# Loading a message-passing kernel's ring tiles in groups of four chunks, and dropping implied waits

## The edit

`loc_dram` and `keep_dram` are laid out so that four chunks' rows are contiguous for each destination partition. Places, keep masks and end places are loaded by one DMA each for four chunks (half of the ring), under one semaphore for the half; the terms still take two DMAs a chunk. The half is loaded when all four of its chunks have been picked. The attributes are loaded and copied into `feat` for two chunks at a time. Waits that another wait of the same engine implies are gone, `end_hot_ready` among them, and `best_done` is counted only once, at the end.

```diff
+FOUR = RING // 2
...
-    loc_dram = nc.dram_tensor("loc_rows", (C, CE), BF16, kind="Internal").ap()
-    keep_dram = nc.dram_tensor("keep_rows", (C, CE), BF16, kind="Internal").ap()
+    loc_dram = nc.dram_tensor("loc_rows", (2, C, ANY), BF16, kind="Internal").ap()
+    keep_dram = nc.dram_tensor("keep_rows", (Q, C, 2 * P), BF16, kind="Internal").ap()
...
-        s_attr = [sem(f"attr_in{r}") for r in range(AHEAD)]
+        s_attr = [sem(f"attr_in{n}") for n in range(AHEAD // 2)]
         s_idx = [sem(f"idx_in{n}") for n in range(2)]
-        s_aux = [sem(f"aux_in{r}") for r in range(RING)]
+        s_aux = [sem(f"aux_in{n}") for n in range(2)]
...
-        AUX = 16 * 5
+        AUX = 16 * (3 + 2 * FOUR)
...
-            def load_aux(s, slot):
-                first = sp.value_load(firsts[0:1, bass.ds(s, 1)], min_val=0, max_val=N - 1)
-                sp.dma_start(loc_ring[:, slot, :],
-                             loc_dram[bass.ds(s, 1), :].rearrange("a (r e) -> (a r) e", r=2).unsqueeze(1)
-                             .broadcast_to([2, WIN, ANY])).then_inc(s_aux[slot], 16)
-                for b in range(2):
-                    sp.dma_start(term_ring[HID * b:HID * b + HID, slot, HID * b:HID * b + HID],
-                                 term_dram[bass.ds(first, WIN), :]).then_inc(s_aux[slot], 16)
-                sp.dma_start(keep_ring[:, slot, :],
-                             keep_dram[bass.ds(s, 1), :].rearrange("a (q c) -> (a q) c", q=Q).unsqueeze(1)
-                             .broadcast_to([Q, D, 2 * P])).then_inc(s_aux[slot], 16)
-                sp.dma_start(end_ring[:, slot, :], end_dram[bass.ds(s, 1), :].rearrange("a (p k) -> (a p) k", p=P)
-                             ).then_inc(s_aux[slot], 16)
+            def load_aux(s, half, count):
+
+
+                lo = FOUR * half
+                hi = lo + count
+                sp.dma_start(loc_ring[:, lo:hi, :].rearrange("p c e -> p (c e)"),
+                             loc_dram[:, bass.ds(s, count), :].rearrange("r c e -> r (c e)").unsqueeze(1)
+                             .broadcast_to([2, WIN, count * ANY])).then_inc(s_aux[half], 16)
+                for slot in range(FOUR):
+                    first = sp.value_load(firsts[0:1, bass.ds(s + min(slot, count - 1), 1)], min_val=0, max_val=N - 1)
+                    for b in range(2):
+                        sp.dma_start(term_ring[HID * b:HID * b + HID, lo + slot, HID * b:HID * b + HID],
+                                     term_dram[bass.ds(first, WIN), :]).then_inc(s_aux[half], 16)
+                sp.dma_start(keep_ring[:, lo:hi, :].rearrange("p c n -> p (c n)"),
+                             keep_dram[:, bass.ds(s, count), :].rearrange("q c n -> q (c n)").unsqueeze(1)
+                             .broadcast_to([Q, D, count * 2 * P])).then_inc(s_aux[half], 16)
+                sp.dma_start(end_ring[:, lo:hi, :],
+                             end_dram[bass.ds(s, count), :].rearrange("c (p k) -> p c k", p=P)
+                             ).then_inc(s_aux[half], 16)
...
-                sp.dma_start(keep_dram[b * P:b * P + r, :],
-                             keep_stage[0:r, b % 2, :, :].rearrange("p q c -> p (q c)")).then_inc(s_staged_out[b % 2], 16)
+                sp.dma_start(keep_dram[:, b * P:b * P + r, :].rearrange("q r c -> r q c"),
+                             keep_stage[0:r, b % 2, :, :]).then_inc(s_staged_out[b % 2], 16)
                 sp.wait_ge(S["end_staged"], b + 1)
                 sp.dma_start(end_dram[b * P:b * P + r, :], end_stage[0:r, b % 2, :]).then_inc(s_staged_out[b % 2], 16)
                 sp.wait_ge(S["loc_staged"], b + 1)
-                sp.dma_start(loc_dram[b * P:b * P + r, :], loc_stage[0:r, b % 2, :]).then_inc(s_staged_out[b % 2], 16)
+                sp.dma_start(loc_dram[:, b * P:b * P + r, :].rearrange("a r e -> r a e"),
+                             loc_stage[0:r, b % 2, :].rearrange("r (a e) -> r a e", a=2)).then_inc(s_staged_out[b % 2], 16)
...
-            for s in range(RING):
-                load_aux(s, s)
-
-            def step(s, slot):
-                sp.wait_ge(S["pick_ready"], s - (RING - 1))
-                load_aux(s, slot)
-
-            def next_idx(i, n):
-
-                sp.wait_ge(s_gather[RING - 1], i * (2 * TURN) + (n - 1) * TURN)
-                load_idx(i * (2 * RING * COLS) + n * (RING * COLS), n % 2)
-
-            for s in range(RING, RING + PRE):
-                step(s, s % RING)
-            next_idx(0, 2)
-            with sp.Fori(0, PAIRS) as i:
-                for u in range(2 * RING):
-                    v = RING + PRE + u
-                    step(i * (2 * RING) + v, v % RING)
-                    if u % RING == RING - 1:
-                        next_idx(i, 3 + u // RING)
-            for s in range(RING + PRE + 2 * RING * PAIRS, C):
-                step(s, s % RING)
-
-            sp.wait_ge(S["best_done"], C)
+            load_aux(0, 0, FOUR)
+            load_aux(FOUR, 1, FOUR)
+
+            def turn(i, n):
+
+                sp.wait_ge(S["pick_ready"], i * RING + (RING * n - FOUR))
+                load_aux(i * RING + RING * n, 0, FOUR)
+                sp.wait_ge(s_gather[RING - 1], i * TURN + n * TURN)
+                load_idx(i * (RING * COLS) + (n + 1) * (RING * COLS), (n + 1) % 2)
+                sp.wait_ge(S["pick_ready"], i * RING + RING * n)
+                load_aux(i * RING + (RING * n + FOUR), 1, FOUR)
+
+            turn(0, 1)
+            with sp.Fori(0, (C // RING - 2) // 2) as k:
+                for n in range(2):
+                    turn(k * 2, 2 + n)
+            sp.wait_ge(S["pick_ready"], C - C % RING - FOUR)
+            load_aux(C - C % RING, 0, C % RING)
+
+            sp.wait_ge(S["best_done"], 1)
...
             def turn_features(i, v):
                 slot, turn = v % RING, i + v // RING
...
             def first_layer(i, v):
                 slot, two = v % RING, v % 2
                 pe.wait_ge(S["feat_t_ready"], i * RING + v + 1)
-                if later(i, v):
-                    pe.wait_ge(S["hid_ready"], i * RING + v)
+
                 pe.matmul(ps_hid[:], w1_blk[:], feat_t[:, two, :], start=True, stop=False, skip_group_check=True)
                 pe.wait_ge(S["edge_hot_ready"], i * RING + v + 1)
-                pe.wait_ge(s_aux[slot], (i + v // RING) * AUX + AUX)
                 pe.matmul(ps_hid[:], term_ring[:, slot, :], edge_hot[:, two, :, :].rearrange("p b c -> p (b c)"),
                           start=False, stop=True, skip_group_check=True).then_inc(S["hid_sum"], 1)
...
             def second_layer(i, v):
                 two = v % 2
                 pe.wait_ge(S["hid_ready"], i * RING + v + 1)
-                if later(i, v):
-                    pe.wait_ge(S["val_ready"], i * RING + v)
...
             def turn_ends(i, v):
                 two = v % 2
                 pe.wait_ge(S["run_ready"], i * RING + v + 1)
-                if later(i, v):
-                    pe.wait_ge(S["ends_split"], i * RING + v)
...
             def pick_ends(i, v):
                 two = v % 2
                 pe.wait_ge(S["ends_split"], i * RING + v + 1)
-                pe.wait_ge(S["end_hot_ready"], i * RING + v + 1)
-                if later(i, v):
-                    pe.wait_ge(S["best_done"], i * RING + v)
...
-            def load_attr(at, part):
-                act.dma_start(attr_ring[:, part, :].rearrange("p (b n) -> p b n", b=2),
-                              attr[bass.ds(at * D, CE * D)].rearrange("(b p n) -> p b n", b=2, p=P)
-                              ).then_inc(s_attr[part], 16)
-
-            def set_attr(i, v):
-
-                act.wait_ge(s_attr[v % AHEAD], (i * (RING // AHEAD) + v // AHEAD) * 16 + 16)
-                nc.scalar.copy(feat[:, v % RING, :, D:2 * D],
-                               attr_ring[:, v % AHEAD, :].rearrange("p (k d) -> p k d", d=D)
+            def load_attr(at, m, count=2):
+
+                lo = m % (AHEAD // 2) * 2
+                act.dma_start(attr_ring[:, lo:lo + count, :].rearrange("p c (b n) -> p (c b) n", b=2),
+                              attr[bass.ds(at * D, count * CE * D)].rearrange("(a p n) -> p a n", a=2 * count, p=P)
+                              ).then_inc(s_attr[m % (AHEAD // 2)], 16)
+
+            def set_attr(i, m, count=2):
+
+                slot, lo = 2 * m % RING, m % (AHEAD // 2) * 2
+                act.wait_ge(s_attr[m % (AHEAD // 2)], i * (RING // AHEAD * 16) + m // (AHEAD // 2) * 16 + 16)
+                nc.scalar.copy(feat[:, slot:slot + count, :, D:2 * D].rearrange("p c k d -> p (c k) d"),
+                               attr_ring[:, lo:lo + count, :].rearrange("p c (k d) -> p (c k) d", d=D)
...
             def take_features(i, v, at):
                 act.wait_ge(S["feat_turned"], i * RING + v + 1)
                 nc.scalar.copy(feat_t[:, v % 2, :], ps_feat[:]).then_inc(S["feat_t_ready"], 1)
-                if not known(i) or v + RING < C:
-                    set_attr(i, v + RING)
```

(55 more changed lines are left out.)

## The program it belongs to

```python
def _L0_gnn_ref(x, edge_index, edge_attr, W1, b1, W2, b2):
    num_nodes = x.shape[0]
    rol, col = (edge_index[0], edge_index[1])
    e_feat = jnp.concatenate([x[rol], x[col], edge_attr], axis=-1)
    h = jax.nn.relu(e_feat @ W1 + b1)
    v = h @ W2 + b2
    x_cand = jax.ops.segment_max(v, col, num_segments=num_nodes)
    return jnp.maximum(x_cand, x[:, -v.shape[-1]:])
h = jnp.maximum(_layernorm(x, axis=-1), 0.0)
x = x + _L0_gnn_ref(h, edge_index, edge_attr_32, L0_gnn_W1, L0_gnn_b1, L0_gnn_W2, L0_gnn_b2)
```

## The kernel as it stood

| what | before |
|---|---|
| median of the runs | 4119.9 us |
| profiled execution, its own time | 4120.33 us |
| span of the profiled execution | 4118.5 us |
| busy in the span: PE, DVE, ACT, POOL | 58%, 31%, 23%, 75% |
| mean busy share of the DMA engines, mean rate | q0 15.2%, q1 10.0%, q10 4.5%; 53 GB/s |
| mean granted TensorE clock | 0.733 of full speed |

### Profiler output for the unedited kernel

How to read it: one execution, slowest core, us unless ns; L and a number is a source line. 1 busy time by engine, 2 the same in 40 slices (tenths; PEclk the granted TensorE clock), 3 DMA queues, 4 the chain that set the end, 5 groups by cost and what they waited for, 6 DMA issues and landing times.

```text
span 4118.5 us, 41726 instructions
## 1 busy us (share of the span) xinstructions
PE 2396.2 (58%) x7428; PEld 1251.6 (30%) x7428; DVE 1291.4 (31%) x3352; ACT 953.8 (23%) x2054; POOL 3078.0 (75%) x3253
## 2 busy tenths in 40 slices
PE   2655555555655565566655655656565555656655
PEld 1323233332322232333333333323333232323323
DVE  6423322332232223223222322322232222322324
ACT  3322222222222222222222222222222222222221
POOL 6777777777777777777777777777777777777775
PEclk9877777777677767767767777777776777776777
DMA  6422232223223222322222222232222223222321
GB/s 162 80 51 50 46 53 49 50 47 53 49 48 53 49 49 48 53 49 48 52 50 49 48 53 49 48 51 50 49 47 52 50 47 52 50 50 46 53 44 26
DMA packets 492276, 216.50 MB, mean 53 GB/s; under 512 B 228951, under 2 KB 490138, under 8 KB 492261
## 3 DMA queue, kind: packets, MB, share of 16 engines
q0 software_dynamic: 103680, 53.11, 15.2%
q1 hardware_dynamic: 278965, 110.39, 10.0%
q10 hardware_dynamic: 109616, 52.85, 4.5%
HBM read 207.12 MB, written 8.90 MB: 52 GB/s over the span
## 4 chain that ended last, share of the span: by engine, by line
POOL 69%; issue 23%; DMA 5%; PE 1%; DVE 1%; POOLq 0%; SPq 0%; ACT 0%; DVEq 0%
POOL feat L401 69%; DMA feat<-h_rows,idx 5%; PE ps_feat L459 1%; POOLq L398 0%; DVE feat L901 0%; POOLq L399 0%; DVE best L711 0%; DMA h_rows<-best 0%; DVE best L721 0%; DVE var L727 0%; DVE mean L716 0%; DVE feat L905 0%; POOL feat L434 0%; PE ps_picked L516 0%; POOLq L408 0%
## 5 line engine op out<-in xcount | busy, mean ns | idle before, releaser
L401 POOL DMA_INDIRECT feat<-h_rows,idx x3224 | 3061.4, 950 | 1001.9 <-issue 959.5
L459 PE MATMUL ps_feat<-ident,feat 128*128 128x128 f32 x1612 | 391.6, 390 | 1615.1 <-DMA feat<-h_rows,idx 1615.1
L841 DVE TENSOR_TENSOR best<-ps_picked,best 32x64 f32 x1612 | 356.2, 221 | 2434.5 <-PE ps_picked L516 2415.2
L459 PEld LDWEIGHTS ps_feat<-ident,feat 128*128 128x128 f32 x1612 | 257.4, 196 | 1698.3 <-issue 1687.4
L481 PE MATMUL ps_hid<-feat_t,w_blk 128*128 128x512 f32 x806 | 672.7, 933 | 16.4 <-ACT feat_t L638 16.4
L638 ACT COPY feat_t<-ps_feat 128x512 f32<-128x512 f32 x403 | 236.2, 586 | 1726.9 <-PE ps_feat L459 1718.9
L628 ACT ACTIVATE hidden<-ps_hid,b_col 128x512 f32<-128x512 f32 x403 | 277.0, 687 | 1072.8 <-PE ps_hid L484 1066.6
L484 PE MATMUL ps_hid<-edge_hot,term_ring 128*128 128x512 f32 x806 | 511.3, 722 | 6.2 <-DVE edge_hot L814 6.2
L516 PE MATMUL ps_picked<-end_hot,ends 128*128 128x256 f32 x1612 | 468.6, 439 | 1.1 <-DVE ends L828 0.9
L516 PEld LDWEIGHTS ps_picked<-end_hot,ends 128*128 128x128 f32 x1612 | 354.3, 305 | 282.1 <-issue 276.7
L493 PE MATMUL ps_val<-hidden,w_blk 128*64 128x256 f32 x1612 | 421.1, 619 | 0.7 <-ACT hidden L628 0.6
(11 more groups left out here) (93 smaller groups left out, 326.3 us busy)
## 6 DMA issues: line engine op xcount, KB each, us to landing
attr_ring<-edge_attr_in ACTq DMA_DIRECT2D x403, 128.0 KB
feat<-h_rows,idx POOLq DMA_INDIRECT x3224
loc_ring<-loc_rows SPq DMA_DIRECT2D x403, 128.0 KB
keep_ring<-keep_rows SPq DMA_DIRECT2D x403, 64.0 KB
term_ring<-term_rows SPq DMA_DIRECT2D x806, 16.0 KB
end_ring<-end_rows SPq DMA_DIRECT2D x403, 2.0 KB
term_rows<-best SPq DMA_DIRECT2D x3, 896.0 KB
idx<-src_cols_in SPq DMA_DIRECT2D x51, 32.0 KB
```

The costliest lines, as they stand in the source:

```text
L401: nc.gpsimd.indirect_dma_start(feat[:, slot, k, 0:D], None, h_dram, bass.IndirectOffsetOnAxis(ap=idx[:, v % (2 * RING), k:k + 1].bitcast(U ...
L459: mm = pe.transpose(ps_feat[:, to:to + P], feat[:, slot, 2 * c:2 * c + 2, :].rearrange("p a k -> p (a k)"), ident[:])
L841: mm = nc.vector.tensor_tensor(col, ps_pick[D * q:D * q + D, WIN * q:WIN * q + WIN], col, ALU.max)
```

## On the chip

New time over old: 1.002, so close to no change.

The change made the kernel slower by a little: 4129.67 us (4125.27 to 4134.1) against 4120.47 us (4118.05 to 4125.21), 31 runs of each, a ratio of 1.002 with a 95% interval of 1.0014 to 1.0025. That is 9.2 us, outside the predicted range and on its slow side.

What follows compares the result with a forecast made beforehand. GpSimd's issue of the gathers was taken as the bound; 29.4 us of start, some 4044 us of gathers and 43 us of drain were put at 4119.9 less 0 to 1 us: 4119.3 us, range 4111 to 4127.

Steps and rivals of the forecast that it cites:

- What bounds the kernel: Mid-run on GpSimd: issuing the gathers sets the time, 1.25 us each, some 4044 us for 3224; TensorE, VectorE, ScalarE less busy.
- Start and drain unchanged: Kernel's ends: first gather waits for node rows stored at 29.4 us; drain after the last landing takes 43 us.
- The change takes nothing from the gathers: GpSimd's 3224 gathers: count, shape and wait on the transposed features stay, so some 4044 us remain.
- The waits left out: Waits removed from engines other than SyncE: off the path, except a few in the drain worth under 1 us.
- Traffic hardly slows it: GpSimd's issue under DMA load: it kept 40 issues in 50 us early on, at a DMA share of 0.48.
- The rival I named: Ring half filled too late, TensorE behind, GpSimd waiting 0.3 us in 100 turns: 4150 us; slower by over 0.2% had 0.09.

## Review

### Why the prediction was wrong

I predicted 4119.3 us, in a range of 4111 to 4127; the changed kernel took 4129.67 us. The main cause: more of GpSimd's gathers collide with VectorE's `edge_hot`, and their busy time grew by 8.7 us.

- **What bounds the kernel: right.** GpSimd issues 3224 indirect DMAs one after another, 1.25 us apart, and the span follows them. In eight kernels the span was the gathers' busy time plus 1056 to 1059 us.
- **Start and drain unchanged: right.** The first gather begins at 30 us in both kernels, and 43 us pass between the last landing and the end.
- **"The change takes nothing from the gathers": the step that failed.** Count, shape and waits stayed as I said, and I took their duration for a constant. It isn't: a gather takes 0.94 us, but up to 0.26 us more when VectorE's `edge_hot` operation (a TENSOR_SCALAR from one SBUF tensor to another, 0.46 us, whose form the change leaves alone) has started 0.06 to 0.22 us before it. The change as a whole moved the starts of `edge_hot` into that moment: 114 times instead of 76, with 112 gathers over 1.05 us instead of 79 and the gathers' busy time up from 3061.4 to 3070.1 us. These 8.7 us cover the 8.1 us by which the span grew. The proof: with `edge_hot` written as a TENSOR_TENSOR with one input in PSUM, which costs VectorE 0.2 us more a chunk, the kernel before took 4103.38 us and the changed one 4103.47 us, and no gather past the first 60 us took over 0.97 us. With the same `edge_hot` merely run after `end_hot` instead of ahead of it, 0.6 us later, the changed kernel took 4115.91 us.
- **The waits left out as work off the path, worth nothing but under 1 us in the drain: right for the drain, wrong for the rest.** The drain went from 43.1 to 42.8 us. But the changed kernel with its waits put back took 4116.66 us, 13 us less than without them. With the attributes one chunk at a time again but the waits left out it took 4126.19 us. So with the loads grouped by four, leaving out the waits carries the loss, and copying the attributes in pairs adds 3.5 us to it. How the waits move `edge_hot` is seen in two of the eight ring slots alone, and the rest stays open.
- **"Traffic hardly slows it": right.** The kernel before with the loads of places, masks and end places grouped by four, and nothing else changed, took 4117.35 us (ratio 0.9991 to the kernel before, 0.9982 to 1.0): no cost, a small gain at most. The rival I named, a half of the ring that comes too late, didn't come about either: GpSimd's longest wait for TensorE is 0.3 us.
- **The range was too narrow** for a kernel whose bound operation showed a mean of 950 ns where a single one in the timeline showed 0.94 us. The difference, some 6 ns over 3224 gathers or 19 us, was the part of the time that a shift can move; I hadn't asked what it was made of. The long gathers cost 15.8 us beyond their 0.943 us before, 24.4 us after, 10.2 us with `edge_hot` run later, and under 3 us with it recast.

The Trainium skill has a mechanism that fits, in "SBUF — State Buffer", section "Who interferes with whom": VectorE in a two-port mode and GpSimd share a pair of SBUF ports, `tensor_scalar` can enter such a mode and `tensor_tensor` has none, and a DMA from GpSimd's queue is held up because GpSimd can't get at the ports to write its descriptors. It adds that a `tensor_tensor` with both inputs in SBUF still contends with GpSimd's reads; the recast one has an input in PSUM. The trace agrees with who can collide: past the first 60 us the changed kernel has 103 long gathers with `tensor_scalar` and none with `tensor_tensor`. The page also says that whoever issues first has the pair for its whole instruction. Where `edge_hot` is first the trace agrees: started 0.1 us ahead, it makes the gather 0.23 us longer, and started 0.3 us ahead, 0.03 us, so the gather waits for about what is left of `edge_hot`. Where the gather is first the trace differs: an `edge_hot` started 0.05 to 0.35 us into a gather runs in its usual 0.46 us and the gather in its 0.94 us. By the page's rule every such pair should have shown a wait. No trace here shows the ports themselves.

### What to carry to other kernels

Where GpSimd's DMA issue bounds a kernel, look for VectorE operations of the form SBUF to SBUF with a single tensor source (here a TENSOR_SCALAR; no other form was tried) and try them recast with an operand in PSUM, even at a cost to VectorE; here that was worth 17 us of 4120. Compare the mean duration of the bounding instruction with its median: an excess in a few instances can be a collision, and then a change that shifts the other engines by a few tenths of a microsecond can move the time up or down through it. So don't score such a change by "work removed off the path": test it with the collision taken away.

### What the runs showed that I had not expected

- The delay has a simple form, the same before and after. Where `edge_hot` starts d us ahead of a gather (d from 0.08 to 0.32), the gather is longer by 0.33 - d us: 0.23 us at 0.1 us, 0.03 us at 0.3 us. Where `edge_hot` starts within 0.07 us ahead of a gather, it is `edge_hot` that takes longer (up to 0.53 us instead of 0.46). Where it starts 0.5 to 0.7 us into a gather, it ends 1.19 us after the gather's start whenever it began, and so takes up to 0.71 us. In between, 0.37 to 0.48 us into a gather, it makes that gather 0.03 to 0.11 us longer. So the gather seems to need what they share twice, briefly after its start and again from about its middle; that is a reading of these durations, and no trace shows it.
- Grouping the small loads moved the moment when the gathers' rows reach TensorE. Before, the first transpose began 4.7 to 4.9 us after the start of the chunk's last gather in six of eight slots and at 2.6 us in two. With the grouped loads alone it began at 2.6 us in four slots, 4.7 us in two and 5.3 us in two; in the changed kernel at 2.4 us in four, 3.9 us in two and 5.5 us in two. On a path that gathers don't bound, this might show; here nothing waits for it.
- 31 runs of one kernel spread over 7 to 9 us, where with the collisions gone five runs stayed within 1.3 us (before) and 2.8 us (changed). Five runs drawn from the 31 mostly spread over 4 to 5 us, so this is a sign that the collisions make part of the spread, but with five runs it isn't shown.
